# Queries and keys as two fp16 parts, score products of two heads on 64-row tiles of TensorE

**Trace summary.** One profiled execution on the slowest core, in us unless ns is written; L12 is line 12 of the kernel. 1 busy time (PEld: TensorE's weight loads), 2 busy tenths in 40 slices (PEclk: granted clock), 3 DMA queues, 4 the chain that ended last, 5 costly groups with the idle time before them and its releaser, 6 DMA issues.

```text
span 1078.6 us, 24703 instructions
## 1 busy us (share of the span) xinstructions
PE 980.4 (91%) x8168; PEld 593.6 (55%) x8171; DVE 729.2 (68%) x1727; ACT 504.6 (47%) x965; POOL 420.7 (39%) x417
## 2 busy tenths in 40 slices
PE   6799998998999989999989776899999999999995
PEld 3133443333433424433433232898898989998995
DVE  3688788888888888888886755454455545554553
ACT  4267675675675665756756641222222222222221
POOL 5016324644464365166254554123233323322332
PEclk9599999999999999999999998999999999999998
DMA  5845563763764645546636235234534353434332
GB/s 156 191 121 145 147 183 82 231 169 109 216 179 113 206 134 173 172 109 188 186 87 199 79 143 193 45 49 119 124 51 117 49 126 49 117 49 120 47 48 39
DMA packets 118473, 136.43 MB, mean 126 GB/s; under 512 B 30960, under 2 KB 108912, under 8 KB 115344
## 3 DMA queue, kind: packets, MB, share of 16 engines
q1 hardware_dynamic: 100928, 99.62, 33.7%
q0 software_dynamic: 14064, 34.51, 13.8%
q10 hardware_dynamic: 3424, 1.60, 0.5%
HBM read 83.05 MB, written 52.37 MB: 126 GB/s over the span
## 4 chain that ended last, share of the span: by engine, by line
PE 68%; DVE 13%; DMA 8%; ACT 4%; issue 3%; POOL 1%; SPq 0%; POOLq 0%; ACTq 0%; DVEq 0%
PE PV L1339 15%; PE A L1326 14%; PE PV L1204 10%; PE A L1183 8%; PE Bp L1192 7%; DVE mx L745 6%; PE M L1096 4%; DMA meta_in<-rows_d 3%; PE M L1138 3%; PE M L1104 2%; DMA qst<-mneg 2%; ACT pT L629 2%; PE M L1122 1%; PE M L1152 1%; DMA out_rows<-pvs,meta_id 1%
## 5 line engine op out<-in xcount | busy, mean ns | idle before, releaser
L745 DVE TENSOR_REDUCE mx<-A 128x1 f32<-128x512 f32 x512 | 334.5, 684 | 100.0 <-PE A L1183 97.7
L629 ACT ACTIVATE pT<-Bp 128x512 f32<-128x512 f32 x512 | 283.1, 598 | 172.0 <-PE Bp L1192 170.0
L1183 PE MATMUL A<-kst,qst 96*128 96x512 bf16 x512 | 204.0, 400 | 25.7 <-DVE mx L745 15.8
L490 POOL DMA_INDIRECT out_rows<-pvs,meta_id x68 | 112.7, 1657 | 282.4 <-DVE pvs L1052 253.7
L1192 PE MATMUL Bp<-qst,kst 98*128 98x512 bf16 x512 | 197.8, 389 | 16.6 <-ACT pT L629 8.1
L690 ACT ACTIVATE xt<-A 128x512 f32<-128x512 f32 x136 | 81.3, 598 | 262.5 <-DVE xnT L1045 250.1
L1339 PE MATMUL PV<-whl,xnT 128*128 128x256 f16 x1632 | 189.4, 273 | 11.0 <-DVE xnT L1045 11.0
L1326 PE MATMUL A<-xT,whl 128*128 128x128 f16 x3264 | 193.4, 219 | 2.8 <-DVE xT L1035 2.0
L1326 PEld LDWEIGHTS A<-xT,whl 128*128 128x128 f16 x3264 | 187.3, 98 | 5.7 <-issue 3.4
L1339 PEld LDWEIGHTS PV<-whl,xnT 128*128 128x128 f16 x1632 | 156.5, 98 | 29.4 <-DVE xnT L1045 12.4
L1183 PEld LDWEIGHTS A<-kst,qst 96*128 96x128 bf16 x512 | 50.3, 99 | 194.1 <-DVE mx L745 103.3
(11 more groups left out here) (168 smaller groups left out, 958.7 us busy)
## 6 DMA issues: line engine op xcount, KB each, us to landing
wst<-in_w SPq DMA_DIRECT2D x16, 1024.0 KB, 8.0
wsp<-wsh SPq DMA_DIRECT2D x16, 1024.0 KB, 4.5
whl<-wsp POOLq DMA_DIRECT2D x8, 2048.0 KB, 8.9
xrow<-rows_d SPq DMA_DIRECT2D x71, 128.0 KB, 2.2
scr_k<-parts SPq DMA_DIRECT2D x48, 128.0 KB
kst<-scr_k SPq DMA_DIRECT2D x32, 192.0 KB, 3.9
scr_q<-parts SPq DMA_DIRECT2D x48, 128.0 KB
qst<-scr_q SPq DMA_DIRECT2D x32, 192.0 KB, 3.1
```

The source lines that it names most:

```text
L490: pool.indirect_dma_start(out, bass.IndirectOffsetOnAxis(meta_id[:, 0:1], axis=0), ys, None, compute_op=ALU.add).then_inc(S["scat"], 16)
L629: nc.scalar.activation(pT[:, s % 2, j, :], Bp[:, j % 2, :], ACT.Exp).then_inc(S["exp"], 1)
L745: v.tensor_reduce(mx[:, (h // 4) % 2, h % 4, j:j + 1], A[:, bank["a", k], :], AX.X, ALU.max).then_inc(S["red"], 1)
L1183: mm(A[:, bank["a", k], :], qst[0:KS, g, h % 4, P * j:P * j + P], kst[0:KS, g, h % 4, :], start=True, stop=True).then_inc(S["a_done"], 1)
```

**Starting point.**

| what | value |
|---|---|
| median of 3 runs | 1091.58 us (1082.84 to 1092.12) |
| the profiled execution, its time / its span | 1080.21 us / 1078.6 us |
| TensorE (PE) busy | 980.4 us, 91% |
| VectorE (DVE) busy | 729.2 us, 68% |
| ScalarE (ACT) busy | 504.6 us, 47% |
| GpSimd (POOL) busy | 420.7 us, 39% |
| mean granted TensorE clock | 0.967 |
| DMA moved | 136.43 MB in 118473 packets |

**Computes.**

```python
# xattn, with q = layernorm(x) and k = v = ctx
wq = (q @ wq_w.T + wq_b).reshape(b, t, H, DH)
wk = (k @ wk_w.T + wk_b).reshape(b, t, H, DH)
wv = (v @ wv_w.T + wv_b).reshape(b, t, H, DH)
scores = jnp.einsum('bthd,bshd->bhts', wq, wk) / jnp.sqrt(jnp.float32(DH))
probs = jax.nn.softmax(scores, axis=-1)
attn = jnp.einsum('bhts,bshd->bthd', probs, wv).reshape(b, t, d)
x = x + attn @ wo_w.T + wo_b
# ffn, with xf = layernorm(x)
probs = jax.nn.softmax(xf @ router_w.T, axis=-1)
topv, topi = jax.lax.top_k(probs, 2)
topv = topv / (topv.sum(axis=-1, keepdims=True) + 1e-09)
# each token: the two experts' w2(gelu(w1 x)), weighted by topv, added to x
```

**Change tried.** Queries and keys become two fp16 parts (values scaled by 4), multiplied in three products (high-high, low-high and high-low), 48 rows for `score_a` and 50 for `score_b`. Two heads lie in one stack, at rows 0 and 64. The order of the heads alternates between the two halves. The negated maximum is stored divided by 1024 against rows of 1024. ScalarE writes the biased sum in fp32 and GpSimd makes both parts, so VectorE's `part_rest` is gone. The value bias goes into the output bias once, so GpSimd's `values` is gone and ScalarE writes `vaug` itself. The router's logits are made on four column tiles, the two best experts are found by counting how many are ahead, in 17 operations in place of 35, and ranking is placed two steps earlier.

```diff
-PARTS = 3
-KS, KM = 96, 98
+PARTS = 2
+KS, KM = 48, 50
+UP, TOP = 4.0, 1024.0
+HEADS = (2, 0, 3, 1)
-        qst = sb("qst", [P, 4, 4, T], BF16)          # kst likewise
+        qst = sb("qst", [P, 4, 2, T], F16)
@@ load_stack
-                    st, src, runs = ((qst, scr[0], RUNS), (kst, scr[1], KRUNS))[i]
-                    for r0, nr, c0, c1 in runs:
-                        sp.dma_start(st[r0:r0 + nr, g], ...)
+                    for z in range(2):
+                        runs = (((0, 0, 2), (32, 0, 1)), ((0, 0, 1), (16, 0, 2)))[i]
+                        for r0, c0, c1 in runs:
+                            sp.dma_start(st[64 * z + r0:64 * z + r0 + DH * (c1 - c0), g], ...)
@@ split (GpSimd)
-                nc.gpsimd.tensor_copy(parts[:, i, 1, :], rest[:, i % 2, :]).then_inc(S["p2"], 1)
-                nc.gpsimd.tensor_tensor(parts[:, i, 2, :], rest[:, i % 2, :], parts[:, i, 1, :], ALU.subtract)
+                nc.gpsimd.tensor_copy(parts[:, i, 0, :], rest[:, i % 2, :]).then_inc(S["hi"], 1)
+                nc.gpsimd.tensor_tensor(parts[:, i, 1, :], rest[:, i % 2, :], parts[:, i, 0, :], ALU.subtract)
@@ part1 (ScalarE)
-                nc.scalar.activation(parts[:, i, 0, :], M[m], ACT.Identity, bias=bqk[:, i:i + 1]).then_inc(S["p1"], 1)
+                nc.scalar.activation(rest[:, i % 2, :], M[m], ACT.Identity, bias=bqk[:, i:i + 1],
+                                     scale=UP).then_inc(S["raw"], 1)
@@ batch (ScalarE)
-                        nc.scalar.activation(pT[:, s % 2, j, :], Bp[:, j % 2, :], ACT.Exp).then_inc(S["exp"], 1)
+                        nc.scalar.activation(pT[:, s % 2, HEADS[j], :], Bp[:, j % 2, :], ACT.Exp,
+                                             scale=DH ** -0.5 / UP ** 2).then_inc(S["exp"], 1)
@@ VectorE
-            def part_rest(n, i, first, m=2):
-                ...
-                v.scalar_tensor_tensor(rest[:, i % 2, :], M[m], bqk[:, i:i + 1], parts[:, i, 0, :],
-                                       ALU.add, ALU.subtract).then_inc(S["r_s"], 1)
@@ route (VectorE; all steps but the first three)
+                if step == 3:
+                    i_ = v.tensor_tensor(ahead[:], L..., lg..., ALU.subtract)         # 128x256
+                if step == 4:
+                    i_ = v.tensor_tensor(ahead[:], ahead[:], tie..., ALU.is_ge)       # 128x256
+                if step == 5:
+                    i_ = v.tensor_reduce(rank[:], ahead[:], AX.X, ALU.add)
+                if step == 6:
+                    i_ = v.tensor_scalar(mask[:], rank[:], 2.0, None, ALU.is_lt)
+                if step == 7:
+                    i_ = v.tensor_tensor(pick[:], rank..., iota_e..., ALU.is_equal)
@@ lgT_piece
-                    i_ = mm(M2[0:E, :], rw[:, c, :], xn2T[:, c, :], start=(c == 0), stop=(c == KC - 1))
+                    for tt in range(TT):
+                        i_ = mm(M2[32 * tt:32 * tt + 32, 0:P], rw[:, c, :], xn2T[:, c, P * tt:P * tt + P],
+                                start=(c == 0), stop=(c == KC - 1))
@@ score_a
+                g, hh, qt, z = (h // 4) % 4, h // 2 % 2, 2 * (h % 2) + j // 2, j % 2
+                k, rows_z = 4 * S_ + j, slice(64 * z, 64 * z + KS)
-                mm(A[:, bank["a", k], :], qst[0:KS, g, h % 4, P * j:P * j + P], kst[0:KS, g, h % 4, :],
+                mm(A[:, bank["a", k], :], qst[rows_z, g, hh, P * qt:P * qt + P], kst[rows_z, g, hh, :],
@@ score_b
+                z, hh = HEADS[j] // 2, HEADS[j] % 2
+                rows_z = slice(64 * z, 64 * z + KM)
-                mm(Bp[:, j % 2, :], kst[0:KM, g, j, P * kc:P * kc + P], qst[0:KM, g, j, :],
+                mm(Bp[:, j % 2, :], kst[rows_z, g, hh, P * kc:P * kc + P], qst[rows_z, g, hh, :],
@@ counts and placement
-RT = 15
-WT = 12
-PT = 8
+RT = 8
+WT = 5
+PT = 3
```

More of the change, by code:

```diff
@@ L54, in build @@
 def build(nc, x, ctxT, wqT, wkT, wvT, woT, bq, bk, bv, bo, rwT, w1, w2, out):
-    scr = [nc.dram_tensor(f"scr_{n}", [B, NH, PARTS, DH, T], BF16).ap() for n in "qk"]
+    scr = [nc.dram_tensor(f"scr_{n}", [B, NH, PARTS, DH, T], F16).ap() for n in "qk"]
     wsp = nc.dram_tensor("wsp", [E, P, 8 * HID], F16).ap()
@@ L81, in build @@
         wo = sb("wo", [P, KC, D])
-        rw = sb("rw", [P, KC, E])
+        rw = sb("rw", [P, KC, 32])
         bqk = sb("bqk", [P, 4])
-        bvb = sb("bvb", [P, D])
+        bvT = sb("bvT", [P, KC])
         bob = sb("bob", [P, D])
@@ L117, in build @@
         lg = sb("lg", [P, TT, E])
-        rt = sb("rt", [P, 14, TT, E])
-        sm = sb("sm", [P, 12, TT])
+        lgT = sb("lgT", [P, P])
+        lgm = sb("lgm", [P, TT, E])
+        ahead = sb("ahead", [P, TT, E, E])
+        rank = sb("rank", [P, TT, E])
+        pick = sb("pick", [P, 2, TT, E])
+        ex = sb("ex", [P, 2, TT, E])
+        pos = sb("pos", [P, TT, E])
+        sm = sb("sm", [P, 5, TT])
         mask = sb("mask", [P, TT, E], BF16)
         base = sb("base", [P, 2, E])
-        slots = sb("slots", [P, 2 * TT])
         slots_u = sb("slots_u", [P, 2 * TT], U32)
@@ L250, in _ @@
             load_w(wv, wvT, S["cin"])
-            for t_, bias in ((bvb, bv), (bob, bo)):
-                sp.dma_start(t_[:], bias.rearrange("(a n) -> a n", a=1).to_broadcast([P, D])).then_inc(S["cin"], 16)
+            sp.dma_start(bvT[:], bv.rearrange("(c p) -> p c", p=P), allow_slow_non_contiguous=True).then_inc(S["cin"], 16)
+            sp.dma_start(bob[:], bo.rearrange("(a n) -> a n", a=1).to_broadcast([P, D])).then_inc(S["cin"], 16)
             load_w(wo, woT, S["cin"])
-            load_w(rw, rwT, S["cin"])
+            wait(sp, S["rw_zero"], 1)
+            sp.dma_start(rw[:, :, 0:E], rwT.rearrange("(c p) n -> p c n", p=P)).then_inc(S["cin"], 16)
             for i in ORDER[:2]:
@@ L356, in _ @@
                                          pattern=[[1, P]], channel_multiplier=-1), 6)
-            wait(pool, S["cin_q"], 16)
-            once(nc.gpsimd.tensor_scalar(wq[:], wq[:], DH ** -0.5, None, ALU.mult), 7)
-            wait(pool, S["cin_k"], 16 * 3)
[L361 to L370, removed]
+            once(nc.gpsimd.iota(iota_e[:], [[0, TT], [1, E]], base=0, channel_multiplier=0,
+                                allow_small_or_imprecise_dtypes=True), 7)
+            once(nc.gpsimd.iota(tok_id[:], [[P, B * TT]], base=0, channel_multiplier=1), 8)
+            once(nc.gpsimd.memset(pad_row[:], 0.0), 9)
+            once(nc.gpsimd.iota(pad_row[:, W_ID:W_ID + 1].bitcast(I32), [[1, 1]], base=N, channel_multiplier=1), 10)
+            once(nc.gpsimd.tensor_scalar(base[:], iota_e[:, 0:2, :], float(REGION), None, ALU.mult), 11)
+            once(nc.gpsimd.memset(tie[:], 0.0), 12)
+            once(nc.gpsimd.iota(iota_t[:], [[1, TN]], base=0, channel_multiplier=0,
+                                allow_small_or_imprecise_dtypes=True), 13)
+            once(nc.gpsimd.affine_select(out=tie[:], in_=tie[:], compare_op=ALU.is_ge, fill=TINY, base=-1,
+                                         pattern=[[1, E], [-1, E]], channel_multiplier=0), 14)
+            wait(pool, S["cin_k"], 16 * 3)
+            once(nc.gpsimd.tensor_scalar(bqk[:], bqk[:], UP, None, ALU.mult), 15)
             pool.dma_start(out[N:N + P], pad_row[:, 0:D]).then_inc(S["scat"], 16)
@@ L376, in split @@
                 k = 4 * n + ORDER.index(i) + 1
-                wait(pool, S["r_s"], k)
+                wait(pool, S["raw"], k)
                 if not first:
-                    wait(pool, st_part[i], 48 * n)
-                nc.gpsimd.tensor_copy(parts[:, i, 1, :], rest[:, i % 2, :]).then_inc(S["p2"], 1)
[L381 to L393, removed]
+                    wait(pool, st_part[i], 16 * PARTS * n)
+                nc.gpsimd.tensor_copy(parts[:, i, 0, :], rest[:, i % 2, :]).then_inc(S["hi"], 1)
+                wait(pool, S["hi"], k)
+                nc.gpsimd.tensor_tensor(parts[:, i, 1, :], rest[:, i % 2, :], parts[:, i, 0, :],
+                                        ALU.subtract).then_inc(S["lo"], 1)
             def expert_low(e, k):
@@ L408, in residual @@
                 wait(pool, S["xr_in"], 16 * (t + 1))
+                if t == 0:
+                    wait(pool, S["bo_s"], 1)
                 nc.gpsimd.tensor_tensor(xr[:], xr[:], bob[:].rearrange("p (a d) -> p a d", a=1).to_broadcast([P, TT, D]),
@@ L436, in _ @@
             wait(pool, S["cin"], 16 * 5)
-            wait(pool, S["ones_s"], 1)
-            for g in range(4):
-                values(0, g, True)
+            for c in range(KC):
+                nc.gpsimd.tensor_scalar(bvc[:, c], ones[:], bvT[:, c:c + 1], None, ALU.mult).then_inc(S["bvc"], 1)
             def batch(b, first, last):
                 n, t = b + 1, b - 1
-                if not first:
-                    values(b, 3, False)
                 if not last:
@@ L510, in _ @@
             act.preload_act_table_set("natural_log_exp_and_others")
+            act.wait_ge(S["top_src"], 1)
+            for z in range(2):
+                act.dma_start(kst[64 * z + KS:64 * z + KM].rearrange("p g h t -> p (g h) t"),
```

(131 more changed lines are left out.)

142 lines of the change are left out of this document (59 added, 83 removed).

**Forecast.** TensorE bounded the attention batches; after the change VectorE would, just above TensorE. Eight batches, each 11.7 us shorter, give 94 us and the start perhaps 4: 1091.6 - 98 = 993 us, between 962 and 1035.

**Effect.** The kernel now needs 4.7% less time.

| | before | after |
|---|---|---|
| median | 1087.21 us (4 runs, 1082.25 to 1092.12) | 1035.93 us (4 runs, 1031.69 to 1040.62) |
| ratio of the times | | 0.953, 95% interval 0.9458 to 0.9601 |
| profiled execution, its time / its span | 1080.21 / 1078.6 us | 1036.89 / 1035.3 us |
| mean granted TensorE clock | 0.967 | 0.946 |
| packets, MB | 118473, 136.43 | 102125, 119.55 |

The account below looks back on a forecast made before the run.

Parts of the forecast that it names:

- TensorE then needs about 55 us.: Attention batch: TensorE's 70.3 us falls by 14.1 us for paired score matmuls and about 1 us for the router's product.
- The base: Attention batch before the change: TensorE's busy share of a 75.3 us batch, 70.3 us, taken as its need.
- The pairs: Score products of a batch: neighbours on different 64-row halves run side by side, so 64 x 0.22 = 14.1 us vanish.
- The switches: Between 64-row products and the value product: a drain at each switch, 0.2 us at 128 steps, priced only in the slower case.
- The 63.6 us of the sum: Attention batch after the change: VectorE's 56.6 us at 89% busy gives 63.6 us, 11.7 less than before.
- the 89%: VectorE's assumed busy share in a changed batch, since lockstep through three A and two Bp banks keeps it above the floor.
- VectorE becomes the first limit: Attention batch: VectorE keeps 64.1 - 7.5 = 56.6 us of work and limits the batch, just above TensorE.
- The strongest other side: Score products: halves don't overlap and 128 steps lose 0.2 us each, so about 1110 us; chance of slower 0.03.
- Start and end: Outside the batches: the start gives perhaps 4 us; the expert stage, from 640 on, is untouched.

**Why the prediction was wrong.**

The direction was right and so was the mechanism of the pairs: products on different halves of the rows run side by side. The time, 1035.9 us for a forecast of 993 in a range of 962 to 1035, was not. A batch shrank by 7.0 us, from 75.4 to 68.4, and I had 11.7.

**The main causes of the measured gain** are two: the pairs, the largest single effect, which more than repay what half rows cost, and the lighter and earlier work around them. With both products moved to the same half, so that no pair runs side by side, the kernel took 1098.4 us, 1.1% more than before the change, where the changed one took 1035.9: the pairs are worth 62 us of the kernel and 10.0 us per batch. But they must first pay for the use of half the rows. With all rows in one product and no pairs the kernel took 1056.1 us: half rows without pairs cost 42 us, 6.2 per batch. So the row tiling nets 20 us, 3.8 per batch. The other 27 us, 3.1 per batch, of the way from the 1083.1 us that the kernel before took beside these runs come from the rest of the change. Over the whole kernel this rest is the larger part. The split is not exact: up to 1.5 of the 3.8 us can be a routing operation that met a long GpSimd operation in the run with all rows in one product, and up to 1 of the 3.1 us can be the clock, by what a stretch at half clock costs.

**The step that failed: "TensorE then needs about 55 us."** It was to be TensorE's need per batch: the busy share before, 70.3 us, less 64 pairs and 1 us for the router. With the reductions and the exponentials of the changed kernel halved, a batch still takes 63.5 us. The step had three faults.

- The base. I took TensorE's busy share for its need. With the same two operations halved the kernel before still takes 74.0 us per batch, 3.4 of them at half clock: TensorE also stands in chains that shorter reductions and exponentials don't remove (a transposition waiting for the normalised rows, the ranking waiting for the routing).
- The pairs. I counted 64 and 14.1 us. In the trace 51 start together, 11.2 us. What held the partners of the other 13 was not followed one by one; with both other engines' operations halved 54.5 start together.
- The switches. I gave them a price only in the sentence on the other side. Between a 64-row product and a 128-row piece the distance grew from 0.22 to 0.31 us on the way in and as much on the way out, with 0.10 us more inside a projection or output piece: 3.7 us of a batch by the counts. By the starts in the two traces, waits included, the distances from scores to other pieces add up to 10.6 us per batch after and 8.3 before, those from other pieces to scores to 13.3 after and 11.3 before: 4.3 us of the pairs' gain given back.

11.2 - 4.3 = 6.9 us is nearly the measured 7.0, but partly by luck, since two more terms of about 3 us cancel: the rest of the change saves 3.1 us, and 3.5 us more than before (4.9 for 1.4) are waits for the other engines and clock.

**The 63.6 us of the sum.** They were 56.6 us of VectorE's work at 89% busy, and no row stood behind the 89%. VectorE was busy for 211.0 of 250 us in the changed kernel, 84%, as before the change (212.5, 85%): 57.8 us of work in 68.4. Its longest wait there was again the one for TensorE's score product.

**"VectorE becomes the first limit": wrong.** I forecast 56.6 us of work for it, and its share gives 57.8, so the size was right. But taking 16.9 us off it, by reductions over half the keys, made a batch only 3.9 us shorter. Its chains, not its amount of work, sat on the path, in two places. One is the wait of the transposition. These are TensorE's waits in the kernel before, 200 to 500 us, in four batches:

```profile
PE A L1183 <- DVE mx L745: 8.0, 12, 0.9
PE M L1083 <- DVE xn L730: 5.1, 4, 1.3
PE A L1183 <- DVE base L857: 0.9, 4, 0.2
```

5.1 us in four batches are 1.3 us each, and step 4 of a batch, where the transposition is, fell from 6.3 to 5.0 us with all rows in one product. VectorE's rest operations were not its cause: with four operations of their size put back at their old steps, step 4 stayed at 5.1 us, as in the changed kernel. What the chain shows is small operations that met GpSimd's work on the query and key parts and on the values:

```profile
279.70 0.33 DVE L715 TENSOR_TENSOR nt<-nt 128x4 f32<-128x4 f32 x1
280.06 0.51 DVE L719 SCALAR_TENSOR_TENSOR nt<-mv,nt 128x4 f32<-128x4 f32 x1
280.62 1.17 POOL L382 TENSOR_TENSOR parts<-rest,parts 128x512 bf16<-128x512 f32 x1
280.81 1.00 DVE L723 TENSOR_TENSOR nt<-nt 128x4 f32<-128x4 f32 x1
281.85 1.38 DVE L730 TENSOR_SCALAR xn<-xt,mv,nt 128x256 f32<-128x256 f32 x4
283.38 0.63 PE L1083 MATMUL M<-ident,xn 128*128 128x128 f32 x4 [1.24 <-DVE xn L730]
```

L723, the last of the four, took 1.00 us and ended with the GpSimd operation (281.81 and 281.79); in the changed kernel it takes 0.16 us. From the first of the four to the normalisation passed 2.15 us before and 0.8 us after the change. No run moved the GpSimd work alone. The wait is absent from TensorE's list in the run with all rows in one product:

```profile
PE A L1159 <- DVE base L831: 5.9, 4, 1.5
PE A L1143 <- DVE pick L794: 3.1, 4, 0.8
```

The other place is the routing: steps 10 to 15 fell from 29.1 to 27.0 us in that run. The two together are the 3.1 us. The wait for the bank that the routing frees (`base`) grew from 0.9 to 5.9 us in four batches there, as another small operation met a GpSimd operation and took 2.13 us. How the 2 us divide between fewer operations, their earlier place, the router's product on column tiles and the clock was not tried: the kernel before has 3.4 us at half clock in each of these batches, in step 14, and that run has them in one of four, which took 1.3 us more than its neighbours.

**The clock, which I had left out.** TensorE's clock was at half speed, 1.2 of 2.4 GHz, for 71 us of the span before and for 112 us after. Neighbouring batches of the changed kernel with 6.8 us and 3.4 us of it differ by about 1.2 us. Its last batch had 24.4 us at half speed (6.8 before) and took 68.2 us (66.7 before); with all rows in one product the last batch had 6.8 us of it and took 65.2. That the clock is what cost it the gain is likely but not shown. Where it fell, the stretches of the changed kernel show:

```profile
291.00:294.00 3.00, 2.52 (x17) 0.60 (x16) 2.96 (x8) 2.36 (x6) 2.92 (x5) 1.00 0.38 146
294.00:298.40 4.40, 2.71 (x25) 0.82 (x24) 4.40 (x12) 3.04 (x6) 4.15 (x6) 1.00 0.31 81
298.40:301.90 3.50, 3.50 (x15) 0.48 (x13) 3.46 (x8) 1.24 (x3) 3.32 (x2) 0.51 0.00 0
```

TensorE had been busy for 2.71 of 4.40 us while it waited for the routing and for banks; behind that the granted clock is 0.51, and its busy time of 3.50 of 3.50 us is work done at half speed.

**The strongest other side.** I had put the kernel without overlapping pairs, but with a switch cost of 0.2 us at each of 128 steps, at about 1110 us. With the pairs taken away it took 1098 us. The time was near, but partly by luck: half rows cost 42 us and not 26, and the rest of the change, which that sentence left out, saves 27. Nor is the switch to the value product what costs: it starts 0.31 us after a score before and after the change. The cost is at the projections, the output and the transpositions, and it belonged into the main sum as well.

**Start and end.** I had 4 us for the start; the first exponential comes 6.4 us earlier. The expert stage was to stay and took 2.3 us more in the profiled execution.

**What to carry to other kernels.**

A product on half the rows is no faster by itself; it pays only if its partner on the other half follows at once, and every full-row piece between them costs about 0.3 us of switching, so count the switches beside the pairs. The busy share of an engine with an in-order queue is not its need: shorten the other engines' work in a run, and what the loop still takes is the floor from which a saving can be subtracted. An operation on VectorE costs only where TensorE's queue waits for the chain behind it, here the normalisation and the routing, and there a small one that meets a GpSimd operation can cost more than a wide one elsewhere: look at the mean time of small operations in such chains.

**What the runs showed of the hardware that was not expected.**

- The run with TensorE busier had the lower clock: with 48-row products on one half it was busy 242.2 of 250 us at a granted clock of 0.93, with 96-row products 236.7 of 250 us at 1.00. Whether the smaller products themselves or the drains lower it, no run here tells apart.
- A small VectorE operation can take many times its work. In the changed kernel one of 128x64 took 1.47 us, and ended within 0.1 us of a long GpSimd operation, in six of its eight batches:

```profile
299.37 2.35 POOL L411 TENSOR_TENSOR xr<-xr,bob 128x1024 f32<-128x1024 f32 x1
...
300.32 1.47 DVE L833 TENSOR_TENSOR pick<-pick,pos 128x64 f32<-128x64 f32 x1
```

  With all rows in one product the timing of the two engines differed, the GpSimd operation met a 128x4 operation (2.13 us) instead, and the one of 128x64 took 0.19 us. The reductions of PSUM banks beside the same GpSimd operation kept their 0.68 us.
